# Layer-2 value weights centred on the chip, squares of all eight context tiles on ScalarE

## The edit

The value weights of layer 2 are stored as rows of 384 outputs, and so is the value bias. Each row now has its own mean over the outputs taken off on the chip, so that every row of a layer-2 context has mean zero, and its variance is the sum of its squares. ScalarE sums the four rows (three of weights, one of bias) at the start of slot 1, VectorE negates the means and takes them off among the sides of slot 2, and ScalarE splits the centred weights and bias at the end of slot 1, no longer at its start. All eight layer-2 contexts are squared by one ScalarE pass each; VectorE has no `bn_stats` and `bn_aggr` there, and its read of the bank is a plain product with `a_row`. ScalarE also squares closing tile 2 of the last graph, which VectorE's `bn_stats` did.

```diff
-ACT_STATS = (1, 2, 3)
-ACT_SQUARES = (0, 1)
+ACT_SQUARES = (0, 1, 2)
...
-        def context_moments(n):
-            ...
-            nc.scalar.activation(h_f[n % 2][:, 0:D], src[:, 0:D], ACT.Identity, accum_out=c_sum[:, n:n + 1]).then_inc(c_summed, 1)
-            act.wait_ge(c_summed, done)
-            nc.scalar.activation(c_mean_neg[:, n:n + 1], c_sum[:, n:n + 1], ACT.Copy, scale=-1.0 / D).then_inc(c_mean, 1)
-            act.wait_ge(c_mean, done)
-            nc.scalar.activation(h_f[n % 2][:, 0:D], src[:, 0:D], ACT.Square, bias=c_mean_neg[:, n:n + 1],
+        def context_squares(k, n):
+            act.wait_ge(c_done, k * NT + n + 1)
+            wait(act, c_squared, (k - NB) * NT + n - 1)
+            nc.scalar.activation(h_f[n % 2][:, 0:D], context_bank(k, n)[:, 0:D], ACT.Square,
                                  accum_out=c_square[:, n:n + 1]).then_inc(c_squared, 1)
+        def row_sum(i):
+            src = stages[1][:, i, :] if i < DC else b_row[1][:, :]
+            wait(act, summed, i - 1)
+            nc.scalar.activation(h_f[i % 2][:, 0:D], src, ACT.Identity, accum_out=sums_out[:, i:i + 1]).then_inc(summed, 1)
...
                 if k == 1:
-                    layer_weight_hi(5)
                     act.wait_ge(rows_loaded, 6 * 16)
-                    nc.scalar.copy(b_parts[:, :], b_row[1][:, :]).then_inc(b_hi, 1)
+                    act.wait_ge(wl_staged[1], 3 * 16)
+                    for i in range(DC + 1):
+                        row_sum(i)
+                    act.wait_ge(summed, DC + 1)
                 exp_row(k, 0)
...
+            if k == 1:
+                act.wait_ge(centred, DC + 1)
+                layer_weight_hi(5)
+                nc.scalar.copy(b_parts[:, :], b_row[1][:, :]).then_inc(b_hi, 1)
...
+        for n in range(NT):
+            context_squares(SLOTS - 2, n)
         for n in RELU_ACT[0]:
             relu(0, n)
...
-        context_moments(1)
+        context_squares(SLOTS - 1, 0)
+        context_squares(SLOTS - 1, 1)
         closing_squares(0)
-        context_moments(2)
-        context_moments(3)
-        closing_squares(1)
+        context_squares(SLOTS - 1, 2)
         for n in closing_pieces(0)[1]:
             layernorm(0, 1, n)
+        context_squares(SLOTS - 1, 3)
+        closing_squares(1)
+        closing_squares(2)
         for n in ACT_CLOSING[1]:
             layernorm(1, n, n)
...
# VectorE, context_centered(k, n)
-            nc.vector.bn_stats(stats1[:, n, :], src[:, 0:D]).then_inc(c_stats, 1)
+            dve.wait_ge(c_squared, (k - NB) * NT + n + 1)
             denominator(k, n)
-            mean_var(k, n)
-            dve.wait_ge(c_mv, k * NT + n + 1)
-            ...
-            nc.vector.scalar_tensor_tensor(z[:, n, :], src[:, 0:D], mv1[:, n, 0:1], a_row[:, :], ALU.subtract,
-                                           ALU.mult).then_inc(c_read, 1)
+            nc.vector.tensor_tensor(z[:, n, :], src[:, 0:D], a_row[:, :], ALU.mult).then_inc(c_read, 1)
+        def negate_means():
+            dve.wait_ge(summed, DC + 1)
+            nc.vector.tensor_scalar(means_neg[:, :], sums_out[:, :], -1.0 / D, None, ALU.mult).then_inc(means_ready, 1)
+        def centre_rows(which):
+            dve.wait_ge(means_ready, 1)
+            for i in which:
+                row = stages[1][:, i, :] if i < DC else b_row[1][:, :]
+                nc.vector.tensor_scalar(row, row, means_neg[:, i:i + 1], None, ALU.add).then_inc(centred, 1)
...
             for r in range(DC + 2, 3 * DC):
                 side_lo(k + 1, r)
+                if k == 1 and r == DC + 2:
+                    negate_means()
+                    centre_rows((0, 1))
+                if k == 1 and r == DC + 3:
+                    centre_rows((2, DC))
...
             context_centered(k, n)
-            if n == NT - 1:
-                closing_moments(1, n - 1)
             scale_context(k, n)
             residual(1, n)
         closing_moments(1, NT - 1)
```

More of the change, by code:

```diff
@@ L124, in build @@
     shift2 = [sb(f"shift2_{u}", [P, NT]) for u in range(NB)]
-    c_sum, c_mean_neg, c_square = (sb(name, [P, NT]) for name in ("c_sum", "c_mean_neg", "c_square"))
+    c_square = sb("c_square", [P, NT])
+    sums_out, means_neg = sb("sums_out", [P, DC + 1]), sb("means_neg", [P, DC + 1])
     r_sum, r_mean_neg, r_square = (sb(name, [P, NT]) for name in ("r_sum", "r_mean_neg", "r_square"))
@@ L231, in build @@
     pick_ready, b_hi, b_lo = sem("pick_ready"), sem("b_hi"), sem("b_lo")
-    c_summed, c_mean, c_squared = sem("c_summed"), sem("c_mean"), sem("c_squared")
+    c_squared = sem("c_squared")
+    summed, means_ready, centred = sem("summed"), sem("means_ready"), sem("centred")
     relu_done, res_pool = sem("relu_done"), sem("res_pool")
@@ L898, in closing_squares @@
             act.wait_ge(r_mean, n + 1)
-            nc.scalar.activation(stage1[:, 1 + n, :], y[1][:, n, :], ACT.Square, bias=r_mean_neg[:, n:n + 1],
+            wait(act, r_squared, n - 1)
+            nc.scalar.activation(stage1[:, 1 + n % 2, :], y[1][:, n, :], ACT.Square, bias=r_mean_neg[:, n:n + 1],
                                  accum_out=r_square[:, n:n + 1]).then_inc(r_squared, 1)
@@ L1206, in context_centered @@
             dve.wait_ge(c_done, k * NT + n + 1)
[L1207 to L1210, removed]
-                                               ALU.mult).then_inc(c_read, 1)
-                return
-            nc.vector.bn_stats(stats1[:, n, :], src[:, 0:D]).then_inc(c_stats, 1)
-            denominator(k, n)
-            mean_var(k, n)
-            dve.wait_ge(c_mv, k * NT + n + 1)
-            if k == SLOTS - 1:
-                dve.wait_ge(res_pool, NT)
-            nc.vector.scalar_tensor_tensor(z[:, n, :], src[:, 0:D], mv1[:, n, 0:1], a_row[:, :], ALU.subtract,
-                                           ALU.mult).then_inc(c_read, 1)
+            if k == SLOTS - 1 and n == 0:
+                dve.wait_ge(res_pool, NT)
+            dve.wait_ge(c_squared, (k - NB) * NT + n + 1)
+            denominator(k, n)
+            nc.vector.tensor_tensor(z[:, n, :], src[:, 0:D], a_row[:, :], ALU.mult).then_inc(c_read, 1)
[7 more added lines that the diff above has]
+                nc.vector.tensor_scalar(row, row, means_neg[:, i:i + 1], None, ALU.add).then_inc(centred, 1)
         def scale_context(k, i):
@@ L1227, in scale_context @@
             dve.wait_ge(c_read, k * NT + tiles[-1] + 1)
-            by_act = k == SLOTS - 1 and tiles[0] in ACT_STATS
-            nc.vector.scalar_tensor_tensor(dens[:, cols], std[:, cols], (D - 1.0) ** -0.5 if by_act else STD_SAMPLE,
+            nc.vector.scalar_tensor_tensor(dens[:, cols], std[:, cols], (D - 1.0) ** -0.5 if layer(k) else STD_SAMPLE,
                                            den[:, cols], ALU.mult,
@@ L1499, in deviation @@
             wait(pool, f_ready, pieces_upto(k, -1))
-            if k == SLOTS - 1 and tiles[0] in ACT_STATS:
-                pool.wait_ge(c_squared, ACT_STATS.index(tiles[0]) + 1)
+            if layer(k):
+                pool.wait_ge(c_squared, (k - NB) * NT + tiles[-1] + 1)
                 nc.gpsimd.tensor_tensor(std[:, cols], c_square[:, cols], half[:, cols], ALU.pow).then_inc(std_ready, 1)
```

## The computation

```python
# per graph: N=512 nodes, D=384 features; first a 12-head attention with residual and layernorm, then:
def _layer_norm(z, a, b, eps=0.001):
    mu = jnp.mean(z, axis=-1, keepdims=True)
    sigma = jnp.std(z, axis=-1, keepdims=True, ddof=1)
    return (z - mu) / (sigma + eps) * a + b
for l in range(2):
    m_left = jnp.einsum('bsh,oh->bso', h, W_left[l])
    m_right = jnp.einsum('bsh,oh->bso', h, W_right[l])
    ...                                    # u_left, u_right, joined to u by the triangles of adj
    delta_exp_u = jnp.exp(u) * adj
    attention = delta_exp_u / (jnp.sum(delta_exp_u, axis=2, keepdims=True) + 1e-10)
    h_lin = jnp.einsum('bsh,oh->bso', h, W_lin[l]) + b_lin[l]
    ctx = jnp.matmul(attention, h_lin)
    h = jax.nn.relu(_layer_norm(ctx, ln_a[l], ln_b[l]))
x = _layernorm(x + h)
```

## Baseline

| | before |
|---|---|
| median of 3 runs | 330.26 us (329.5 to 330.97) |
| profiled execution, time / span of its slowest core | 332.48 us / 330.8 us |
| spans of the cores | 326.2 to 330.8 us |
| busy TensorE / VectorE / ScalarE / GpSimd | 92% / 73% / 58% / 35% |
| chain that ended last: TensorE / VectorE / ScalarE / GpSimd | 66% / 14% / 4% / 4% |

### One profiled run, no edit

One profiled execution on the slowest core, in us unless ns is written; L12 is line 12 of the kernel. 1 busy time (PEld: TensorE's weight loads), 2 busy tenths in 40 slices (PEclk: granted clock), 3 DMA queues, 4 the chain that ended last, 5 costly groups with the idle time before them and its releaser, 6 DMA issues.

```text
span 330.8 us, 5700 instructions; the slowest of 8 cores (326.2 to 330.8 us)
## 1 busy us (share of the span) xinstructions
PE 304.1 (92%) x1956; PEld 255.4 (77%) x1956; DVE 243.1 (73%) x582; ACT 191.0 (58%) x407; POOL 114.5 (35%) x122
## 2 busy tenths in 40 slices
PE   1979999999999979899999999999999999899980
PEld 0768977877787646687779968998799998798970
DVE  2796677988978796876756993568855587689885
ACT  4475888888978976688741554037420274114564
POOL 6099249940000920035040901930033000455054
PEclk9997999999999969999999999999999999999995
DMA  6825744794422249000029200100000000000013
GB/s 142 236 90 133 199 123 104 199 265 99 103 66 67 54 89 317 17 3 1 3 37 248 90 2 0 69 4 1 0 2 0 2 0 1 0 2 1 2 48 143
DMA packets 17772, 24.49 MB, mean 74 GB/s; under 512 B 3280, under 2 KB 10960, under 8 KB 17744
## 3 DMA queue, kind: packets, MB, share of 16 engines
q1 hardware_dynamic: 17744, 24.13, 26.8%
HBM read 14.95 MB, written 1.57 MB: 50 GB/s over the span
## 4 chain that ended last, share of the span: by engine, by line
PE 66%; DVE 14%; issue 5%; POOL 4%; ACT 4%; DMA 4%; SPq 1%; POOLq 0%; DVEq 0%; ACTq 0%
PE bank L640 13%; PE bank L488 12%; PE bank L665 7%; PE bank L709 7%; PE bank L504 7%; PE bank L456 5%; PE bank L481 5%; PE bank L691 4%; PE bank L463 3%; DMA bias<-in_adj 3%; DVE sm L1058 1%; DVE z L1237 1%; DVE pT L1067 1%; DVE stats L1093 1%; POOL weights L1559 1%
## 5 line engine op out<-in xcount | busy, mean ns | idle before, releaser
L821 ACT ACTIVATE sm<-sm,least 128x512 f32<-128x512 f32 x96 | 69.4, 723 | 15.5 <-DVE least L1058 14.6
L1058 DVE CUSTOM_DVE_ANT_0 sm<-bank,bias 128x512 f32<-128x512 f32 x96 | 65.3, 684 | 14.0 <-PE bank L481 13.2
L488 PE MATMUL bank<-ident,sm 128*128 128x128 f32 x384 | 59.9, 280 | 4.1 <-DVE pT L1067 3.8
L488 PEld LDWEIGHTS bank<-ident,sm 128*128 128x128 f32 x384 | 46.8, 143 | 20.1 <-issue 7.7
L1067 DVE COPY pT<-bank 128x512 f32<-128x512 f32 x48 | 32.9, 686 | 13.9 <-PE bank L488 13.9
L456 PE MATMUL bank<-xs,weights 128*128 128x512 f32 x108 | 34.4, 438 | 8.7 <-ACT xs L794 6.7
L481 PE MATMUL bank<-k_stack,q_stack 96*128 96x512 f32 x96 | 42.1, 439 | 0.0
L829 ACT COPY pT<-bank 128x512 f32<-128x512 f32 x48 | 27.7, 577 | 16.3 <-PE bank L488 15.9
L1491 POOL TENSOR_TENSOR m_ends<-m_left 128x384 f32<-128x384 f32 x4 | 4.1, 1024 | 81.7 <-DVE m_right L1134 81.7
L640 PE MATMUL bank<-xs,weights 128*128 128x512 f32 x108 | 29.8, 408 | 1.1 <-DVE m_left L1134 0.6
L456 PEld LDWEIGHTS bank<-xs,weights 128*128 128x128 f32 x108 | 20.7, 206 | 12.8 <-issue 5.3
(11 more groups left out here) (172 smaller groups left out, 602.5 us busy)
## 6 DMA issues: line engine op xcount, KB each, us to landing
q_stack<-q_hi_part SPq DMA_DIRECT2D x40, 64.0 KB, 2.0
k_stack<-k_hi_part SPq DMA_DIRECT2D x40, 64.0 KB, 2.0
aT<-in_adjT SPq DMA_DIRECT2D x2, 1024.0 KB, 7.9
x_raw<-in_xT SPq DMA_DIRECT2D x6, 256.0 KB, 3.8
y<-in_x SPq DMA_DIRECT2D x2, 768.0 KB, 8.2
q_stack<-q_lo_part SPq DMA_DIRECT2D x20, 64.0 KB, 2.0
bias<-in_adj SPq DMA_DIRECT2D x1, 1024.0 KB, 5.4
k_stack<-k_lo_part SPq DMA_DIRECT2D x16, 64.0 KB, 2.0
```

What stands on the lines that cost most here:

```text
L488: last = nc.tensor.transpose(ps_t[T % 2][:, m * P:(m + 1) * P], sm[:, T % RING, m * P:(m + 1) * P], ident[:, :])
L821: nc.scalar.activation(tile, tile, ACT.Exp, bias=least[:, T % RING:T % RING + 1], scale=-1.0, accum_out=sums[G % 2][:, n, j:j + 1]).then_i ...
L1058: nc.vector.tensor_tensor_reduce(out=sm[:, T % RING, :], in0=ps_s[T % 3][:, :], in1=bias[u][:, t // HG, :], scale=1.0, scalar=BIG, op0=ALU ...
```

## Timing with the edit

The edit saved 0.85% of the run time.

The changed kernel took 327.24 us (median of 11 runs, 326.47 to 328.9) against 330.26 us (median of 11 runs of the kernel before, 328.99 to 332.49). The ratio is 0.9915 with a 95% interval of 0.9894 to 0.9936: 3.0 us faster by the medians, 2.8 us by the ratio, within 2.1 to 3.5 us. Four runs (one of the kernel before, three of one variant), in which cores had a granted clock down to 0.81 and the time was 353.5 to 366.0 us, are left out of the medians and ratios of the experiments.

What follows compares the result with a forecast made beforehand. TensorE was taken to bound the kernel, so only its waits and the work behind the last matmul counted: 0.5 + 1.3 + 1.4 = 3.2 us, 330.3 to 327.1 us, range 325.4 to 329.2 us.

Steps and rivals of the forecast that it cites:

- the three gains: Start of slot 1, slot 2 and behind the last contexts: 0.5 + 1.3 + 1.4 = 3.2 us.
- TensorE bounds the kernel: Whole kernel: the end moves only where TensorE waits for VectorE or ScalarE, and behind the last matmul.
- Start of slot 1, 0.5 us forecast: VectorE's four scalings shorten without GpSimd's split beside them; TensorE lost only 0.58 us there, so 0.5 us is won.
- GpSimd's split of the layer-2 value weights, moved to the contexts of slot 1, still ends before the values: Last contexts of slot 1: the moved split's 2.79 us still end before the values.
- the ways to lose: Slot-1 contexts: the split slows VectorE's reads and delays slot 2's values and scores, ending near 331.5 us.
- Slot 2, 1.3 us forecast: First context read wins 0.6 us; masks over 2 us earlier remove the 0.70 us wait before slot 3's scores.
- Behind the last contexts, 1.4 us forecast: VectorE's chain: tile 1 starts about 0.7 us earlier, closing tile 2's statistics go (0.55 plus about 0.3 us).

## Looking back

### Why the prediction was right in its time, and where it was wrong

**What the time came from.** The change made the kernel 3.0 us faster (330.26 to 327.24 us) because VectorE, which TensorE and the end waited for in layer 2, no longer makes the statistics of the contexts and of closing tile 2, nor waits for ScalarE's sum and mean passes. With the squares alone, the weights not centred (so that the mean is left out) and their split left in its old place, the kernel took 327.51 us, as much as with the whole change; with the split moved and nothing else 330.57 us against 330.29 us, no gain. In the traces the squares are worth 3.03 us: 1.66 us in slot 2 and 1.37 us behind the last contexts. The move of the split gave 1.24 us at the start of slot 1 and cost 1.74 us at its contexts.

**The prediction of 327.1 us against 327.24 us.** The forecast named the three gains, but it had a wrong step, and the time came out only because other terms were too small. The terms:

- *TensorE bounds the kernel, and only its waits and the work behind the last matmul can be won:* held. In slots 0 to 2 most of the gain in the traces was TensorE waits that shrank or vanished, of 0.58, 1.29 and 0.70 us.
- *Start of slot 1, 0.5 us forecast:* 1.24 us in the trace, since the stretch from the first context matmul of slot 0 to that of slot 1 (each stretch below is meant so) fell from 40.37 to 39.13 us. The forecast counted only the one wait of 0.58 us ahead of the remaining sides. The weight load for the transposes that feed slot 2's features had also waited 0.43 us for the scalings, and TensorE came to the sides 0.30 us later in the stretch than it does now. The 54 side matmuls took 4.46 and 8.45 us in two pieces and 12.56 us in one, which is 0.35 us. These and the wait make 1.23 us. The mechanism was named, with a misreading: the four scalings did not take 1.0 us each. One took 2.84 us beside the split, and the median is 0.47 us; a mean over a group hides that.
- *GpSimd's split of the layer-2 value weights, moved to the contexts of slot 1, still ends before the values, and so costs nothing:* the step that failed. It did end in time for the values (its 2.67 us were over at 244.58 us, 5.65 us ahead of the first of them). But VectorE's 32-partition subtraction for the bias stood ahead of its read of the first context and ran into the split: 2.72 us instead of 0.88 us. That made TensorE wait 1.48 us for a bank, and the stretch of slot 1 to 2 grew by 1.74 us (the wait, and 0.26 us of matmul time when the contexts ran in two pieces). With that one instruction placed behind the read of the second context the kernel took 325.99 us, 1.25 us less than the whole change by the medians, and the stretch of slot 1 to 2 was back at 39.81 us (39.83 us before the change). The forecast had such a delay among the ways to lose, laid to the reads themselves; these were not slowed (0.61 us in the middle of the split).
- *Slot 2, 1.3 us forecast:* 1.66 us. The wait at the third context fell from 1.29 to 0.48 us, by 0.81 and not 0.6 us. The forecast counted little more than the 0.55 us of statistics; with `bn_aggr` and the wait behind it, 0.76 us had passed between the end of the residual add and the start of the read, now 0.02 us, and the read itself takes 0.54 and no longer 0.62 us. The wait in the scores of slot 3, 0.70 us, vanished as said, though the masks came 1.67 us earlier in the slot (behind its first context matmul) and not over 2 us. These make 1.51 us; the remaining 0.15 us is matmul time, 26.73 us before and 26.58 us after.
- *Behind the last contexts, 1.4 us forecast:* 1.37 us. With slot 3 put back to the old passes the kernel took 329.11 us, 1.9 us more than the whole change by the medians, 1.3 us by the ratios, and the stretch behind the last contexts was 1.37 us longer. The forecast's parts, 0.7 us at tile 1 and 0.85 us ahead of the last tile, add up to 1.55 us, not 1.4 us, and the step that ScalarE and GpSimd finish the earlier tiles in time did not hold fully. Tile 1 did start 0.72 us earlier, but VectorE then waited 0.30 us for the tile's root from GpSimd, a wait that the kernel before did not have. From there to the last tile 0.8 us more was won, mostly by closing tile 2. That 1.4 us came out is in part luck. No run takes the two parts apart; these sizes are read from the two timelines.

So 3.2 us of forecast gains were 1.24 + 1.66 + 1.37 = 4.27 us, and the loss, forecast as nothing, was 1.74 us. The two errors nearly cancelled, which is luck: 2.53 us by the traces, 3.0 us by the medians.

**Why the small subtraction was slow.** In all six kernels it ended 0.40 to 0.42 us behind the GpSimd instruction that was running when it came. In the whole change that was the split, which ended at 244.58 us (subtraction over at 244.99 us). With the subtraction later it was a corner sum, which ended at 247.06 us (over at 247.47 us). In the kernel before it was also a corner sum, from 245.54 to 246.56 us (subtraction from 246.09, 0.88 us long, over at 246.97 us):

```profile
245.54 1.02 POOL L1491 TENSOR_TENSOR m_ends<-m_left 128x384 f32<-128x384 f32 x1 [22.63 <-DVE m_right L1134]
...
246.09 0.88 DVE L1400 TENSOR_TENSOR b_parts<-b_row,b_parts 32x384 fp32r<-32x384 f32 x1
```

The subtraction reads two tensors in SBUF. The context read takes one tensor from SBUF and one from PSUM and was not delayed: with the subtraction moved behind the second read, the first lay inside the split and took 0.61 us. The Trainium skill, "SBUF — State Buffer", section "SBUF: two separate sides", calls the port pair of VectorE and GpSimd "an **exclusive lock**, not a bandwidth split", taken for a whole instruction, and names VectorE's instructions with two SBUF inputs among those that need it when GpSimd's reads SBUF; the traces agree here, with 2.72, 1.33 and 0.88 us for one instruction. By the same section one-input instructions in a two-port mode take the lock too; the scaling that took 2.84 us beside the split and 0.47 us without it would fit, but no run here shows in which mode it ran. Not every such pair met so. Behind the last contexts of the changed kernel a VectorE sum of two SBUF tensors began 0.35 us into a GpSimd root of one column and took its usual 0.56 us:

```profile
320.46 0.56 DVE L1271 TENSOR_TENSOR y<-z,x_raw 128x384 f32<-128x384 f32 x1
```

```profile
320.11 0.73 POOL L1542 TENSOR_TENSOR rstd<-var,half_neg 128x1 f32<-128x1 f32 x1
```

So the delay is shown for GpSimd instructions of 384 columns and more, and the port as its cause rests on the skill's page and this pattern; no run here changed the memory of an input.

What stays open: the medians have the whole change 0.5 us better than the stretches of its one profiled core, the ratio 0.3 us. Both lie inside the interval of 2.1 to 3.5 us, and no run here takes the difference apart.

### What to carry to other kernels

Taking VectorE's statistics off the path paid because ScalarE had room there (in the slot-2 stretch it was busy 8.85 of 28.72 us before the change), and the gain was readable in advance from the waits of TensorE and from the chain behind its last matmul. When a long GpSimd instruction is moved, list what VectorE has in its program beside the new place, small instructions with two SBUF tensors above all, and put those behind the reads that free PSUM banks. And when a group's mean is twice what its size suggests, look at its shortest and longest member: one delayed instruction may carry it all.

### What the runs showed that was not expected

A subtraction of 32 partitions by 384 elements cost 0.88, 1.33 or 2.72 us by nothing but the GpSimd instruction it met, and moving it a few instructions down its own engine was worth 1.3 us of 327 by the medians and 1.8 us by the stretches, where no single gain of the change is larger. The delay works both ways: in the changed kernel the GpSimd instruction that follows the subtraction took 1.31 us (a corner sum, 1.01 us otherwise):

```profile
244.54 1.31 POOL L1508 TENSOR_TENSOR m_ends<-m_left 128x384 f32<-128x384 f32 x1
245.81 1.01 POOL L1508 TENSOR_TENSOR h_ends<-xs 128x384 f32<-128x384 f32 x1
```

The row sums and the centring themselves cost nothing that can be seen: the stretch from the first context matmul of slot 0 to that of slot 1 is 39.13 us with them and 39.13 us in the kernel that only moved the split.
